# Latent attention: where the next tokens, keys and queries are prepared inside the unit loop

### Which function is being tuned?

```python
x = x + _L0_xattn_ref(ctx_512, ctx_512, mask, mask2, _layernorm(x), ...)
x = x + _L0_ffn_ref(_layernorm(x), ...)
x = x + _L1_xattn_ref(_layernorm(x), ctx_512, Wq, w_kc_q, w_kc_kv, W_qr, W_kr, Wo)
x = x + _L1_ffn_ref(_layernorm(x), ...)

def _L1_xattn_ref(hidden_q, kv_c, Wq, w_kc_q, w_kc_kv, W_qr, W_kr, Wo):
    q_hk = (hidden_q @ Wq.T).reshape(b, s, H, K)
    q_big = jnp.einsum('bshk,hkq->bshq', q_hk, w_kc_q)
    kv_rope = kv_c * cos[None] + _rotate_half(kv_c) * sin[None]
    q_r = jnp.einsum('bshq,hqr->bhsr', q_big, W_qr)
    k_r = jnp.einsum('bld,hdr->bhlr', kv_rope, W_kr)
    attn = jax.nn.softmax(jnp.einsum('bhsr,bhlr->bhsl', q_r, k_r), axis=-1)
    ctx_c = jnp.einsum('bhsl,bld->bhsd', attn, kv_rope)
    ctx_lat = jnp.einsum('bhsd,hkd->bshk', ctx_c, w_kc_kv)
    return ctx_lat.reshape(b, s, H * K) @ Wo.T
```

### What was edited?

SyncE issues the loads of the first two token tiles in front of everything else, and waits for the stored rows and columns only before the next batch's keys are loaded. TensorE makes the keys of the pair after next in a pair's unit 7 (split in the next unit 0), and the queries in units 3 and 4, six products each (split in unit 5). Token tiles have their statistics taken in unit 5 and are normalized in unit 7 of an iteration's pairs 0 and 3, are turned in unit 1 of the pair that follows, and are split in its unit 2; the first tile has statistics and normalization ahead of the loop. One iteration more of the loop is written out (three at the end instead of two), and SyncE's loop over the middle batches is written out too.

```diff
@@ iterations
-            with eng.Fori(1, ITERS - 2) as n:
+            with eng.Fori(1, ITERS - 3) as n:
...
-            for n in range(ITERS - 2, ITERS):
+            for n in range(ITERS - 3, ITERS):
@@ which tile, when
-        def ahead(n, j):
-
-            if j >= 2 * 8 or (isinstance(n, int) and n >= ITERS - 2):
+        def present(k):
+            return k if not isinstance(k, int) or k < NT - TPB else None
+
+        def begun(n, j):
+
+            if j >= UNITS or j // 8 not in (0, 3):
                 return None, None
-            return 2 * n + j // 8, j % 8
...
+            return present(2 * n + (1 if j // 8 == 0 else 2)), j % 8
+
+        def turned_tile(n, j):
+
+            if j >= 2 * 8:
+                return None, None
+            return present(2 * n + j // 8), j % 8
@@ SyncE
+            for t in range(2):
+                load_next(0, t)
             sp.sem_inc(kvT_loaded, 16)
...
             sp.wait_ge(kr_stored, 16)
-            sp.wait_ge(rows_stored, 16 * (B - 1))
-            sp.wait_ge(cols_stored, 16 * (B - 1))
...
+                        if first:
+                            sp.wait_ge(rows_stored, 16 * (B - 1))
+                            sp.wait_ge(cols_stored, 16 * (B - 1))
                         load_keys(b + 1)
...
-                    if not last and p % 4 < 2:
-                        load_next(b, p // 4 * 2 + p % 4)
-                    if not last and p % 4 >= 2:
-                        store_next(b, p // 4 * 2 + p % 4 - 2)
+                    if not last and p in (1, 2, 5, 6):
+                        store_next(b, p // 4 * 2 + p % 4 - 1)
+                    if not last and p in (2, 3):
+                        load_next(b, p)
+                    if p in (6, 7) and b + 1 < B - 1:
+                        load_next(b + 1, p - 6)
...
-            with sp.Fori(1, B - 1) as b:
+            for b in range(1, B - 1):
                 batch(b)
@@ GpSimd
-                k, i = ahead(n, j)
-                if i == 2:
...
+                k, i = begun(n, j)
+                if k is not None and i == 6:
+                    power(k)
...
+            power(0)
             iterations(pool, unit, 0)
@@ TensorE
+                    if j % 8 == 3 and (k := turned_tile(n, j)[0]) is not None:
+                        pe.wait_ge(x_lo, k + 1)
                     prepare(p, slot, j % 8)
-                k, i = ahead(n, j)
-                if i == 6:
+                k, i = turned_tile(n, j)
+                if k is not None and i == 1:
                     pe.wait_ge(x_normed, k + 1)
-                    pe.wait_ge(q_lo, 2 * (4 * n + j // 8 + 1) + 2)
+                    pe.wait_ge(k_lo, 4 * n + j // 8 + 2)
...
-                if j % 8 == 0 and next_pair(n, j) is not None and not (isinstance(n, int) and n == 0 and j == 0):
...
-                    keys(*next_pair(n, j))
+                if j % 8 == 7 and j < UNITS and not (isinstance(n, int) and n == ITERS - 1 and j // 8 >= 2):
+
+                    keys(4 * n + j // 8 + 2, j // 8 % 2)
 
             def prepare(p, slot, i):
-                if i == 2:
+                if i == 3:
                     queries(p, slot, 0)
-                elif i == 3:
-                    for c in range(1, KC):
-                        queries(p, slot, c)
+                    queries(p, slot, 1)
+                elif i == 4:
+                    queries(p, slot, 2)
+                    queries(p, slot, 3)
@@ ScalarE and VectorE, alike
             def prepare(p, slot, i):
-                if i == 1:
+                if i == 0:
...
-                if i == 4:
+                if i == 5:
                     keep_queries(p, slot)
@@ VectorE
+                k, i = begun(n, j)
+                if k is not None and i == 5:
+                    statistics(k, j // 8 == 0, n + (1 if j // 8 == 0 else 2))
+                if k is not None and i == 7:
+                    normalize(k, j // 8 == 0)
+
+            def statistics(k, slot, loads):
+                dve.wait_ge(x_loaded[slot], 16 * loads)
+                dve.bn_stats(stats[:], x_raw[:, int(slot), :]).then_inc(x_stats, 1)
...
+            def normalize(k, slot):
+                dve.wait_ge(rstd_done, k + 1)
...
+            statistics(0, 0, 1)
+            normalize(0, 0)
             iterations(dve, unit, OUT_LAG + 1)
```

More of the change, by code:

```diff
@@ L1175, in load_next @@
             def load_next(b, t):
-                if not isinstance(b, int) or b or t >= 2:
+                if b or t >= 2:
                     sp.wait_ge(x_normed, TPB * b + t - 1)
@@ L1274, in unit, with power @@
                     pool.tensor_tensor(prob[:, j % 4, :], prob[:, j % 4, :], rinv[:, j % 4:j % 4 + 1].broadcast_to([P, S]), ALU.mult).then_inc(normed, 1)
-                k, i = ahead(n, j)
-                if i == 2:
-                    pool.wait_ge(x_stats, 3 * k + 3)
-                    pool.tensor_tensor(x_rstd[:], var_eps[:], m_half[:], ALU.pow).then_inc(rstd_done, 1)
+                k, i = begun(n, j)
+                if k is not None and i == 6:
+                    power(k)
+            def power(k):
+                pool.wait_ge(x_stats, 3 * k + 3)
+                pool.tensor_tensor(x_rstd[:], var_eps[:], m_half[:], ALU.pow).then_inc(rstd_done, 1)
             pool.memset(m_half[:], -0.5).then_inc(half_made, 1)
@@ L1376, in unit @@
                     ins.then_inc(x_turned, 1)
-                if j % 8 == 0 and next_pair(n, j) is not None and not (isinstance(n, int) and n == 0 and j == 0):
-                    if (done := turned_next(n, j)) is not None:
-                        pe.wait_ge(x_lo, done)
-                    keys(*next_pair(n, j))
+                if j % 8 == 7 and j < UNITS and not (isinstance(n, int) and n == ITERS - 1 and j // 8 >= 2):
+                    keys(4 * n + j // 8 + 2, j // 8 % 2)
             def prepare(p, slot, i):
-                if i == 2:
+                if i == 3:
                     queries(p, slot, 0)
-                elif i == 3:
-                    for c in range(1, KC):
-                        queries(p, slot, c)
+                    queries(p, slot, 1)
+                elif i == 4:
+                    queries(p, slot, 2)
+                    queries(p, slot, 3)
             def turn_rows(b):
@@ L1452, in unit @@
                                    accum_out=rsum[:, j % 4:j % 4 + 1]).then_inc(exp_done, 1)
+                k, i = turned_tile(n, j)
+                if k is not None and i == 2:
+                    act.wait_ge(x_turned, k + 1)
+                    after(act, x_stored, 16 * k)
+                    act.activation(xT_next[:, :, 0, :], ps_qk[:].rearrange("p (c n) -> p c n", n=P), ACT.Copy).then_inc(x_hi, 1)
                 if j % 4 == 2 and (at := lagged(n, j, PV_LAG + 4)) is not None:
@@ L1464, in unit @@
                     prepare(np[0], np[1], j % 8)
[L1465 to L1469, removed]
             def split_rows(b):
@@ L1486, in _ @@
             split_rows(0)
-            prepare(0, 0, 1)
+            prepare(0, 0, 0)
             split_rows(1)
             split_cols(1)
-            prepare(0, 0, 4)
+            prepare(0, 0, 5)
             for b in range(2, B):
@@ L1545, in unit @@
                     prepare(np[0], np[1], j % 8)
[L1546 to L1553, removed]
+                k, i = turned_tile(n, j)
+                if k is not None and i == 2:
                     dve.wait_ge(x_hi, k + 1)
                     dve.tensor_tensor(xT_next[:, :, 1, :], ps_qk[:].rearrange("p (c n) -> p c n", n=P), xT_next[:, :, 0, :].bitcast(F32), ALU.subtract).then_inc(x_lo, 1)
[L1556 to L1559, removed]
+                k, i = begun(n, j)
[6 more added lines that the diff above has]
+                dve.bn_stats(stats[:], x_raw[:, int(slot), :]).then_inc(x_stats, 1)
+                past(dve, x_stats, 3 * k + 1, ticks)
+                dve.bn_aggr(mv[:], stats[:]).then_inc(x_stats, 1)
+                dve.wait_ge(x_stats, 3 * k + 2)
+                dve.tensor_scalar(var_eps[:], mv[:, 1:2], LN_EPS, None, ALU.add).then_inc(x_stats, 1)
+            def normalize(k, slot):
+                dve.wait_ge(rstd_done, k + 1)
+                after(dve, x_turned, k)
+                dve.tensor_scalar(xn[:], x_raw[:, int(slot), :], mv[:, 0:1], x_rstd[:], ALU.subtract, ALU.mult).then_inc(x_normed, 1)
             def split_rows(b):
```

### What did one profiled run look like?

The page is one execution under the profiler, slowest core; times in us unless marked ns, Lnnn a source line. Parts: engine busy times, 40 slices in busy tenths (PEclk is TensorE's granted clock), DMA queues, the critical chain, the costliest instruction groups (busy, mean ns, idle before and its releaser), DMA issues. The chain is left out here.

```text
span 1282.5 us, 18688 instructions
## 1 busy us (share of the span) xinstructions
PE 1112.1 (87%) x5589; PEld 831.4 (65%) x5605; DVE 963.3 (75%) x1917; ACT 703.7 (55%) x1403; POOL 424.7 (33%) x400
## 2 busy tenths in 40 slices
PE   4556678988645899999999999999999999959998
PEld 1245454444233678878788878788787888747887
DVE  5889868999764777777777777777767777448885
ACT  4877885666433665655656556565656556311221
POOL 2641103444362433334433334343333333100000
PEclk9966878999776999999999999999999999969999
DMA  8546772010136453655654655636636543060001
GB/s 291 164 159 211 265 272 84 15 52 34 57 98 230 105 162 87 197 195 143 200 171 154 178 177 170 178 110 189 216 101 191 149 140 99 11 239 17 33 33 50
DMA packets 82994, 180.42 MB, mean 141 GB/s; under 512 B 10077, under 2 KB 33143, under 8 KB 82551
## 3 DMA queue, kind: packets, MB, share of 16 engines
q1 hardware_dynamic: 81175, 173.93, 43.1%
q0 software_dynamic: 1760, 5.77, 1.6%
HBM read 109.40 MB, written 35.66 MB: 113 GB/s over the span
## 5 line engine op out<-in xcount | busy, mean ns | idle before, releaser
L1274 POOL TENSOR_TENSOR l_prob<-l_prob,l_rinv 128x512 f32<-128x512 f32 x256 | 266.7, 1042 | 453.5 <-DVE l_rinv L1517 453.5
L1446 ACT ACTIVATE l_pT<-l_psp 128x512 fp32r<-128x512 f32 x256 | 153.5, 600 | 216.8 <-PE l_psp L1337 215.8
L1350 PE MATMUL l_psc<-l_pT,l_kv 128*128 128x512 f32 x768 | 241.1, 422 | 0.0
L1451 ACT ACTIVATE l_prob<-l_pss,l_nmax 128x512 f32<-128x512 f32 x256 | 175.9, 687 | 84.3 <-DVE l_nmax L1526 80.9
L1526 DVE TENSOR_REDUCE l_nmax<-l_pss 128x1 f32<-128x512 f32 x256 | 174.5, 682 | 56.0 <-PE l_pss L1330 54.2
L1530 DVE TENSOR_TENSOR l_pT<-l_psp,l_pT 128x512 fp32r<-128x512 f32 x256 | 176.2, 688 | 46.9 <-ACT l_pT L1446 45.1
L1364 PE MATMUL l_pso<-l_outw,l_cT 128*128 128x512 f32 x768 | 207.9, 394 | 3.1 <-DVE l_acc L1543 3.1
L1337 PE MATMUL l_psp<-ident,l_prob 128*128 128x128 f32 x1024 | 157.9, 277 | 23.7 <-POOL l_prob L1274 22.0
L1337 PEld LDWEIGHTS l_psp<-ident,l_prob 128*128 128x128 f32 x1024 | 123.2, 141 | 74.9 <-POOL l_prob L1274 47.4
L1364 PEld LDWEIGHTS l_pso<-l_outw,l_cT 128*128 128x128 f32 x768 | 143.1, 188 | 39.6 <-DVE l_acc L1543 5.6
L1330 PE MATMUL l_pss<-l_kst,l_qst 128*128 128x512 f32 x512 | 161.5, 397 | 2.5 <-ACT l_prob L1451 2.5
(11 more groups left out here) (215 smaller groups left out, 1794.8 us busy)
## 6 DMA issues: line engine op xcount, KB each, us to landing
l_kst<-l_kpair SPq DMA_DIRECT2D x128, 256.0 KB, 4.4
l_outw<-s_b SPq DMA_DIRECT2D x64, 512.0 KB, 6.6
l_aw<-s_a SPq DMA_DIRECT2D x32, 512.0 KB, 3.3
s_b<-w_bparts SPq DMA_DIRECT2D x16, 512.0 KB, 4.0
s_xT<-l_xTnext SPq DMA_DIRECT2D x12, 512.0 KB, 5.2
l_xT<-s_xT SPq DMA_DIRECT2D x12, 512.0 KB, 5.4
w_outweights<-in_head_weights SPq DMA_DIRECT2D x16, 320.0 KB, 4.7
w_midweights<-in_head_weights SPq DMA_DIRECT2D x16, 288.0 KB, 4.5
```

The source lines that it names most:

```text
L1274: pool.tensor_tensor(prob[:, j % 4, :], prob[:, j % 4, :], rinv[:, j % 4:j % 4 + 1].broadcast_to([P, S]), ALU.mult).then_inc(normed, 1)
L1350: ins = pe.matmul(ps_c[:, slot, :], kv[:, x, c, :], pT[:, slot, y, c, :], start=(c == 0 and m == 0), stop=(c == TPB - 1 and m == 2))
L1446: act.activation(pT[:, (at // 4) % 2, 0, :, (at % 4) * P:(at % 4 + 1) * P], ps_p[:, at % 2, :].rearrange("p (c n) -> p c n", n=P), ACT.Cop ...
L1451: act.activation(prob[:, j % 4, :], ps_s[:, j % 2, :], ACT.Exp, bias=nmax[:, j % 4:j % 4 + 1], accum_out=rsum[:, j % 4:j % 4 + 1]).then_in ...
```

### How long did it take before?

| | us |
|---|---|
| time before, median of 3 (1283.19 to 1289.04) | 1284.65 |
| the profiled execution: its own time | 1284.33 |
| its span in the profile | 1282.5 |
| TensorE matmul (PE) busy | 1112.1 (87%) |
| VectorE (DVE) busy | 963.3 (75%) |
| ScalarE (ACT) busy | 703.7 (55%) |
| GpSimd (POOL) busy | 424.7 (33%) |
| query split on DVE (L1502, 64 of them), mean of one | 0.689 |

### What did the forecast say?

TensorE was taken to bound the stage from about 420 us on, a late load and VectorE its start. Terms -11.35 - 1.77 + 1 + 1 made about -11 us, giving 1273.5 us, range 1267 to 1280 us.

### Faster or slower?

Change in run time: +1.5%.

The changed kernel takes 1302.45 us (median, 1301.30 to 1309.57), against 1284.64 us before: a ratio of 1.0151 (95% interval 1.0126 to 1.0175), slower by 17.8 us. The forecast was 1273.5 us.

What follows compares the result with a forecast made beforehand.

Steps and rivals of the forecast that it cites:

- the new places: Steady part and first pairs: moved token and query work costs about 1 us net in the sum.
- statistics beside the query splits: Steady part: sharing a VectorE unit with two query splits costs TensorE a few tenths of a microsecond per tile, 3 us at most.
- spreading the queries: Pairs before the output products start: issuing queries over two units may return 1 to 2 us.
- the hole at the start: Stage start: VectorE waits 11.56 us for the first token tile, idling TensorE 11.35 us; loads issued in front end this.
- slow clock: First pair: nine query products take 3.99 us instead of 2.22 us at the lower clock; 1.77 us counted as recoverable.
- The next pair's keys: First pair: pair 1's keys are wanted only some 18 us after the loop starts, so their transfer is not too late.
- the first tile ahead of the loop: Before the loop: statistics and normalization take 1.56 us on VectorE, already paid before, plus about 1 us for GpSimd's power.
- TensorE sets the pace in the steady part: From about 420 us on: TensorE, busy 79.56 of 80 us, sets the pace; this stretch gives back next to nothing.
- a late transfer only in the first pair: First pair: with both loads in front, nothing else needs a transfer that comes so late.
- The counter-scenario: Wait reappears at first key move or weights; heavier VectorE unit stalls TensorE 0.5 us per tile: 1291 us; slower 0.04.

### Why was the prediction wrong?

**Main cause.** The change made the kernel slower by 17.8 us because the new places of the query split, the token statistics, the tile's split and the value loads let TensorE wait in a part of the stage where it had hardly waited at all (2.6 us in all before, 29 us after). A unit is one tile of 128 tokens of one head; 8 units make a pair of heads, 32 an iteration of the loop. From the first rowwise maximum of the second iteration to the last one of the stage, the time rose from 620.8 to 650.1 us. Moving the statistics from unit 5 to unit 4, the tile's split ahead of the context's split, and the value loads ahead of SyncE's wait for the queries, all three together (the three waits mended), took it to 627.5 us, and the time from 1302.45 to 1284.12 us.

**The step that failed.** The prediction entered about 1 us net for the new places: some 3 us at most for the statistics beside the query splits, less 1 to 2 us hoped for from spreading the queries. The new place of the tile's split and the later value loads were put at nothing. The seven iterations took 29.3 us more; moved one at a time, the statistics gave back 8.0 us of this, the tile's split 6.9 us and the value loads 4.3 us.

**Right: the hole at the start.** The prediction said that VectorE waits 11.6 us for the first token tile, that TensorE's idle 11.35 us follow from it, and that loads issued in front end this. With the loads in front alone, in the kernel before, the time fell from 1283.61 to 1272.49 us (a ratio of 0.9906). The stretch from the stage's first product to the first maximum of the second iteration fell by 12.5 us (117.2 to 104.7), near the 13.1 us of hole and slow clock that were counted. Of the 1.77 us counted for the clock only 0.92 us came back: the nine query products still took 3.07 us (3.99 before), at a granted clock of 0.74 (0.55 before). The next pair's keys were wanted 22.6 us after the loop's first scores, not 18 us, which made them no less safe.

**Too small: the first tile ahead of the loop.** In the changed kernel the same stretch fell by only 9.2 us. The first tile's statistics and normalization delay the first maximum by 2.2 us, where 1 us was entered. The first iteration itself took 87.1 us, against 86.0 us with the loads in front alone: its fourth pair, which has statistics, took 24.2 us instead of 22.6 us.

**Right, but read one way only: TensorE sets the pace in the steady part.** TensorE was busy 79.56 of 80 us there, and the prediction concluded that the stretch can give back next to nothing. That holds. But a saturated engine has nothing to spare for new waits either, and how far the other engines were from making it wait was not worked out unit by unit. The prediction also began this part too early, at 420 us: from 420 to 460 us, until the output products start, TensorE still waited 6.3 us in the kernel before, mostly for GpSimd's scaling.

**Wrong: the term for statistics beside the query splits.** It was set at a few tenths of a microsecond in each of twelve tiles. Eleven tiles have their statistics inside the loop, and each stall that shows costs 1.1 us. In unit 5 the two query splits on VectorE take 1.41 us and the statistics 1.14 us (653.02 to 654.16, where the next reciprocal starts), and this reciprocal gates GpSimd's scaling and TensorE's turn two units on. TensorE's turn of the probabilities then came 1.73 us after the unit's scores, where 0.46 us is usual. With the statistics in unit 4 that became 0.59 us, as in pairs without statistics, and the seven iterations were 8.0 us shorter. The mean did not show it: VectorE was busy 75% of the span before and 74% after.

The Trainium skill, page "Perfetto Trace Analysis", section "Tensor Engine Instruction (MATMUL, LD_WEIGHTS)", says that ScalarE, VectorE and GpSimd work as strict first-in-first-out queues. The trace agrees: the reciprocal, whose sums were ready at 651.07 us, began at 654.16 us, behind work that it did not depend on.

**Missed: the tile's split ahead of the queries.** The turned tile, the keys and the queries share one PSUM bank, so the queries of unit 3 must wait for the tile's split in unit 2. In the old order the tile's split came in unit 7, where no context split stands ahead of it, and the next user of the bank, the keys one unit later, found it done (split ended at 705.39 us, keys began at 705.88 us). In unit 2 the split stood behind the context's split (0.69 us) and that one's wait for ScalarE (0.95 us), which copies the tile first and the context second; TensorE stood idle for 0.44 to 0.67 us ahead of the queries of ten tiles in the seven iterations, 5.7 us in all. With the tile's split put first, that wait vanished and the seven iterations were 6.9 us shorter.

**Missed: the values' loads.** The prediction looked for a late transfer only in the first pair, and expected none there, rightly. But SyncE's waits are a chain of their own: the queries now end in unit 4, not 3, and all that stands behind SyncE's wait for them goes out later, the next batch's values among it. TensorE waited 6.6 us for these in three batches. With their loads ahead of that wait it waited for none, and the seven iterations were 4.3 us shorter, as some 3 us came back as stalls that these waits had covered. The time by itself fell by 1.8 us only, too close to tell from no effect.

**The counter-scenario had part of it.** It named a VectorE unit heavy enough to stall TensorE by 0.5 us in each tile and priced the slower side at 1291 us. But it joined that to a new wait in the first pair, which did not come, and any slower outcome was given 4 chances in 100.

**Expected, but little gain: queries spread over two units.** Some 1 to 2 us were hoped for in the pairs before the output products start. The second and third pair of the first iteration took 40.8 us together before, 41.5 us in the changed kernel and 40.4 us with the three waits mended; the first pair cannot be compared, as the first tile's statistics left it and its clock differs. Later there is a loss. Pairs without any token work take 22.4 to 22.5 us in the changed kernel (two beside a wait for values apart) and took 22.2 to 22.3 us before, in the last two iterations. If this 0.2 us holds for all 28 pairs of the seven iterations, it makes about 6 of the 6.7 us that remain with the three waits mended. The trace shows it as a later turn in unit 0: in those pairs it comes 0.93 or 0.94 us after the scores, where before it was 0.70 to 0.79 us (the stage's last pair apart). That the query split, now in unit 5, is followed at once by the two heavy units of VectorE is a likely reason; it was not tried, so the cause of this rest stays open. That it is the same in looped and written-out iterations speaks against the written-out code as its cause.

### What carries over to other kernels?

Where one engine is busy all the time, moving work between units can hardly gain and can easily lose: list for each unit what every other engine has to do in it, and give an extra piece to a unit in which the busy engine has a long stretch of its own. When one step is moved a unit later, follow everything that waits for it, the DMA queue's own waits included. A change that mixes a repaired wait with a new order should be timed in its parts: here the two loads issued in front, alone in the kernel before, were worth 11 us, and the rest cost more than that.

### What was not expected of the hardware?

The granted clock at the stage's start differs between runs although the instructions ahead of the loop are the same. Windows of the changed kernel and of the one with the three waits mended, over 17 and 21 us from the stage's first products on:

```profile
361.00:378.00 17.00, 11.78 (x52) 9.13 (x52) 13.31 (x17) 7.87 (x15) 13.79 (x13) 0.80 0.29 71
```

```profile
364.00:385.00 21.00, 15.41 (x52) 11.91 (x53) 14.44 (x18) 8.03 (x15) 14.81 (x14) 0.59 0.29 75
```

Over these windows the mean granted clock was 0.80 and 0.59. While the twelve first query products ran it was 1.00, the upper level (2.4 GHz), in the one and 0.65 on average in the other, and they took 3.00 and 4.47 us. The first scores came 16.7 and 19.4 us after the stage's first product. In both runs TensorE had idled 10.5 us ahead of that product; why its clock rose later in the second is not shown. So a few microseconds between runs can come from there (2.7 us between these two), and effects of that size are better read from a stretch of the trace than from the medians.

SyncE's issue of a transfer is not of a fixed length either: the load of a pair's weights took 0.33 us to issue in the kernel before, where SyncE had waited for the stores to land, and 1.19 us in the changed one, 1.4 us after the issue of the last store began (the stores took about 6 us from issue to landing):

```profile
392.09 0.33 SPq L1149 DMA_DIRECT2D l_aw<-s_a  x1
```

```profile
384.13 1.19 SPq L1148 DMA_DIRECT2D l_aw<-s_a  x1
```
